# Second layer's attention in blocks of 128 tokens held in SBUF, the values' bias added on PE

## What was changed

Layer 1 is told by two units. What is done token by token goes by blocks of 128 tokens on 128 partitions, without regard to images, and four blocks make a group (18 groups, the last of 3 blocks); what is done by image stays by image. The transposed activations of all 9088 tokens (`xrT`, `bT`, `uT`) have room in SBUF. All 82 steps of every engine are written out, with no loop: step i does the values and q, k of image i+2, the scores and rotation of image i+1, the kernel times values of image i, and the parts of those groups that are due. A group's gather is issued 10 steps ahead of its first image, its norm 8, its transposes 6, its base and u 5 to 3 steps ahead.

The base, u and output projections have 512 columns or four blocks of 128. The bias of the values is added by matmuls of a row of ones with the bias row into the same PSUM bank, and ACT takes SiLU straight from PSUM; before, DVE added it. The normalisations, the residuals and q, k become ACT operations with a scale and a bias for each partition; the means and variances' powers are combined on POOL into those scales. The gather takes its row numbers and gates from `slots` and `gates`, which the routing phase now leaves in SBUF; the transposes, the copy and the store of the table to HBM are gone.

Of the new code (what it replaces stands above, and allocations, loads and stores are cut):

```diff
-L1N = 4
+LEAD, HBR = 10, 6
...
-            sp.wait_ge(s("rows_ready"), 1)
-            sp.dma_start(io["slot_gate"].rearrange("g (j p) -> j g p", p=128), rows_f[:]).then_inc(s("tables_stored"), 16)
...
+    GB = 4
+    NG = -(-NT // GB)
+    GW = GB * 128
+        wide = [ctx.enter_context(nc.psum_tensor(f"l1_wide{k}", [128, GW], F32)) for k in range(3)]
+        vps = [ctx.enter_context(nc.psum_tensor(f"l1_vps{k}", [128, 512], F32)) for k in range(2)]
+        sps = [ctx.enter_context(nc.psum_tensor(f"l1_sps{k}", [128, 512], F32)) for k in range(2)]
+        ops = ctx.enter_context(nc.psum_tensor("l1_ops", [128, 512], F32))
...
+        xrT = sb("xrT", [D, N])
+        bT = sb("bT", [D, N])
+        uT = sb("uT", [D, 2, N])
+        qT, kT = sb("qT", [D, 3, T]), sb("kT", [D, 3, T])
+        v = sb("v", [TH, 3, 2, EX])
...
+        def group_of(i):
+            return (T * (i + 1) - 1) // GW
+        def image_of(g):
+            return GW * g // T
+        def last_image(g):
+            return min(B - 1, (GW * (g + 1) - 1) // T)
+        def due(step, first_step, rel):
+            return [g for g in range(NG) if max(first_step(g), 0) + rel == step]
...
+        STEPS = range(-LEAD, B + 9)
...
         @block.gpsimd
...
+            def gather(g, b):
+                done(pool, "h2", GB * (g - 1))
                 settle(pool)
...
+            for step in STEPS:
+                for g in due(step, image_of, -LEAD):
+                    for b in range(blocks(g)):
+                        gather(g, b)
+                    if g == 0:
+                        pool.wait_ge(s("consts_loaded"), nconst)
+                for g in due(step, image_of, -7):
+                    scales_a(g)
+                for g in due(step, image_of, -5):
+                    n = blocks(g)
+                    done(pool, "hb", GB * g + n)
+                    gp.tensor_tensor(hb[:, g % HBR, :n], hb[:, g % HBR, :n], consts["b2"][:].unsqueeze(1).broadcast_to([128, n, D]), ALU.add).then_inc(s("hb2"), 1)
+                for g in due(step, last_image, 3):
+                    scales_b(g)
+                for g in due(step, last_image, 6):
+                    n = blocks(g)
+                    done(pool, "xg", g + 1)
+                    gp.tensor_tensor(xf[:, g % 2, :n], xf[:, g % 2, :n], consts["beta"][:].unsqueeze(1).broadcast_to([128, n, D]), ALU.add).then_inc(s("xf"), 1)
         @block.vector
...
+            def rotate(i):
+                done(dve, "s_done", i + 1)
+                src = sps[i % 2][:TH, :2 * T].rearrange("p (u n) -> p u n", u=2)
+                v_.tensor_tensor(r1[:], src, consts["cosT"][:].unsqueeze(1).broadcast_to([TH, 2, T]), ALU.mult)
+                v_.tensor_tensor(r2[:], src, consts["sinT"][:].unsqueeze(1).broadcast_to([TH, 2, T]), ALU.mult).then_inc(s("r12"), 1)
+                done(dve, "r12", i + 1)
+                v_.tensor_tensor(rot[:, 0], r1[:, 0], r2[:, 1], ALU.subtract)
+                v_.tensor_tensor(rot[:, 1], r1[:, 1], r2[:, 0], ALU.add).then_inc(s("rot"), 1)
+                done(dve, "rot", i + 1)
+                done(dve, "o_done", i - 1)
+                v_.scalar_tensor_tensor(kern[:, i % 2], rot[:], 0.0, rot[:], ALU.max, ALU.mult).then_inc(s("kern"), 1)
...
+            for step in STEPS:
+                if image(step + 1, step):
+                    rotate(step + 1)
+                for g in due(step, image_of, -8):
+                    residual(g)
+                    moments(h2, mv_a, pw_a, nm_a, g, "a", EPS_RMS)
+                for g in due(step, last_image, 2):
+                    n, k = blocks(g), g % 2
+                    done(dve, "out_done", g + 1)
+                    done(dve, "hb2", g + 1)
+                    if g >= 2:
+                        dve.wait_ge(r3_stored[k], 16 * (g // 2))
+                    v_.tensor_tensor(h3[:, k, :n], wide[2][:, :128 * n].rearrange("p (b d) -> p b d", b=n), hb[:, g % HBR, :n], ALU.add).then_inc(s("h3"), 1)
+                    done(dve, "h3", g + 1)
+                    moments(h3, mv_b, pw_b, nm_b, g, "b", EPS_LN)
+                for g in due(step, last_image, 5):
+                    n, k = blocks(g), g % 2
+                    done(dve, "x3", GB * g + n)
+                    v_.tensor_tensor(xf[:, k, :n], xf[:, k, :n], consts["gamma"][:].unsqueeze(1).broadcast_to([128, n, D]), ALU.mult).then_inc(s("xg"), 1)
+                if image(step, step):
+                    i = step
+                    done(dve, "o_done", i + 1)
+                    done(dve, "uT", group_of(i) + 1)
+                    part = uT[:, :, T * i:T * i + T]
+                    v_.tensor_tensor(part, ops[:, :2 * T].rearrange("p (c n) -> p c n", c=2), part, ALU.mult).then_inc(s("uo"), 1)
         @block.scalar
...
+            for step in STEPS:
+                if image(step + 2, step):
+                    i = step + 2
+                    mine = bT[:, T * i:T * i + T]
+                    done(act, "bT", group_of(i) + 1)
+                    done(act, "s_done", i - 2)
+                    a_(qT[:, i % 3], mine, ACT.Identity, bias=consts["gb"][:, 1:2], scale=consts["gb"][:, 0:1])
+                    a_(kT[:, i % 3], mine, ACT.Identity, bias=consts["gb"][:, 3:4], scale=consts["gb"][:, 2:3]).then_inc(s("qk"), 1)
+                for g in due(step, image_of, -6):
+                    done(act, "scales_a", g + 1)
+                    done(act, "xr_transposed", g - 1)
+                    settle(act)
+                    for b in range(blocks(g)):
+                        a_(xr[:, g % 2, b], h2[:, g % 2, b], ACT.Identity, bias=bx[:, g % 2, b:b + 1], scale=sx[:, g % 2, b:b + 1]).then_inc(s("xr"), 1)
+                    done(act, "h3", g - HBR + 1)
+                    for b in range(blocks(g)):
+                        a_(hb[:, g % HBR, b], h2[:, g % 2, b], ACT.Identity, bias=bh[:, g % 2, b:b + 1], scale=sh[:, g % 2, b:b + 1]).then_inc(s("hb"), 1)
+                for g in due(step, image_of, -5):
+                    w, n = GW * g, 128 * blocks(g)
+                    done(act, "xr_transposed", g + 1)
+                    a_(xrT[:, w:w + n], wide[0][:, :n], ACT.Copy).then_inc(s("xrT"), 1)
+                for g in due(step, image_of, -4):
+                    w, n = GW * g, 128 * blocks(g)
+                    done(act, "b_done", g + 1)
+                    a_(bT[:, w:w + n], wide[1][:, :n], ACT.Silu, bias=consts["b1c"][:, 2:3]).then_inc(s("bT"), 1)
+                    done(act, "u0_done", g + 1)
+                    a_(uT[:, 0, w:w + n], wide[0][:, :n], ACT.Silu, bias=consts["b1c"][:, 0:1]).then_inc(s("u0"), 1)
+                for g in due(step, image_of, -3):
+                    w, n = GW * g, 128 * blocks(g)
+                    done(act, "u1_done", g + 1)
+                    a_(uT[:, 1, w:w + n], wide[1][:, :n], ACT.Silu, bias=consts["b1c"][:, 1:2]).then_inc(s("uT"), 1)
+                if image(step + 2, step):
+                    i = step + 2
+                    done(act, "v_done", i + 1)
+                    done(act, "o_done", i - 2)
+                    a_(v[:, i % 3], vps[i % 2][:TH, :].rearrange("p (u e) -> p u e", u=2), ACT.Silu).then_inc(s("v"), 1)
+                for g in due(step, last_image, 4):
+                    k = g % 2
+                    done(act, "scales_b", g + 1)
+                    if g >= 2:
+                        act.wait_ge(xf_stored[k], 16 * (g // 2))
+                    settle(act)
+                    for b in range(blocks(g)):
+                        a_(xf[:, k, b], h3[:, k, b], ACT.Identity, bias=bc[:, k, b:b + 1], scale=pw_b[:, k, 1, b:b + 1]).then_inc(s("x3"), 1)
+                    done(act, "x3", GB * g + blocks(g))
+                    for b in range(blocks(g)):
+                        a_(h3[:, k, b], h3[:, k, b], ACT.Identity, bias=br[:, k, b:b + 1], scale=sr[:, k, b:b + 1]).then_inc(s("r3"), 1)
         @block.tensor
...
+            for step in STEPS:
+                if image(step + 1, step):
+                    i = step + 1
+                    done(pe, "qk", i + 1)
+                    done(pe, "r12", i - 1)
                     for u in range(2):
+                        ins = mm(sps[i % 2][:TH, T * u:T * u + T], kT[:, i % 3, TH * u:TH * u + TH], qT[:, i % 3], start=True, stop=True)
+                    ins.then_inc(s("s_done"), 1)
+                if image(step + 2, step):
+                    i = step + 2
+                    done(pe, "xrT", group_of(i) + 1)
+                    done(pe, "v", i - 1)
+                    for u in range(2):
+                        at = T * i + TH * u
+                        mm(vps[i % 2][:TH, EX * u:EX * u + EX], xrT[:, at:at + TH], w1[:, EX:2 * EX], start=True, stop=False)
+                        ins = mm(vps[i % 2][:TH, EX * u:EX * u + EX], consts["one"][:], consts["b1v"][:], start=False, stop=True)
+                    ins.then_inc(s("v_done"), 1)
+                for g in due(step, image_of, -6):
+                    done(pe, "u0", g)
```

(168 more changed lines are left out.)

206 lines of the change are left out of this document (26 added, 180 removed).

## The program it belongs to

```python
# h: after the first layer's attention; y, gw: the chosen expert's output of a token and its gate
h = h + y * gw                                   # h2 in the kernel
x = (h - mean) * rsqrt(var + 1e-5)               # layer norm, no weights
z = x * rsqrt(mean(x * x) + 1e-6) * norm_scale   # xr in the kernel
uv = silu(z @ W1 + b1)                           # 128 -> 640
u, v, base = split(uv, [256, 512])               # widths 256, 256, 128
q, k = base * gamma0 + beta0, base * gamma1 + beta1
qk = rope(q @ k.T / 128)                         # per image, 142 x 142, rotated along the keys
out = (u * (relu(qk) ** 2 @ v)) @ W2 + b2 + x
h = h + out                                      # h3 in the kernel
x = (h - mean) * rsqrt(var + 1e-5)
xf = (x - mean(x)) * rsqrt(var(x) + 1e-5) * gamma + beta   # to the spline tiles
r3 = h + x                                       # to the last sum
```

## Baseline

| | before |
|---|---|
| median of 3 runs | 4875.8 us (4863.63 to 4897.81) |
| profiled execution | 4870.87 us |
| its span | 4869.0 us |
| PE busy | 3080.0 us (63%) |
| DVE busy | 2703.7 us (56%) |
| POOL busy | 2084.0 us (43%) |
| ACT busy | 1805.6 us (37%) |
| mean granted PE clock | 0.686 |

### Profiler output for the unedited kernel

One profiled execution on the slowest core, in us unless ns is written; L12 is line 12 of the kernel. 1 busy time (PEld: TensorE's weight loads), 2 busy tenths in 40 slices (PEclk: granted clock), 3 DMA queues, 4 the chain that ended last, 5 costly groups with the idle time before them and its releaser, 6 DMA issues. The chain is left out here.

```text
span 4869.0 us, 67352 instructions
## 1 busy us (share of the span) xinstructions
PE 3080.0 (63%) x18427; PEld 2509.4 (52%) x18427; DVE 2703.7 (56%) x8277; ACT 1805.6 (37%) x6716; POOL 2084.0 (43%) x3351
## 2 busy tenths in 40 slices
PE   5778888888888888888874085555555521132320
PEld 2367677767777777777754075444444410122220
DVE  0045655666565555555646053656565664499981
ACT  0034444444444444534532043111111100599870
POOL 0023333333333332342330501777777603687766
PEclk9967877887787777777875587666666655555555
DMA  9600000000000000000001221001000012222214
GB/s 337 161 6 8 8 5 8 8 8 5 7 8 6 7 8 7 6 8 6 6 7 48 72 91 47 20 21 22 21 22 22 20 67 64 71 73 71 68 53 115
DMA packets 238133, 197.46 MB, mean 41 GB/s; under 512 B 37789, under 2 KB 226995, under 8 KB 233290
## 3 DMA queue, kind: packets, MB, share of 16 engines
q1 hardware_dynamic: 193306, 151.93, 10.9%
q0 software_dynamic: 27296, 19.18, 1.7%
q10 hardware_dynamic: 17344, 23.63, 1.4%
HBM read 130.97 MB, written 65.68 MB: 40 GB/s over the span
## 5 line engine op out<-in xcount | busy, mean ns | idle before, releaser
L383 POOL TENSOR_SCALAR l_rstd<-l_mv 71x2 f32<-71x2 f32 x192 | 39.5, 206 | 1123.7 <-DVE l_mv L441 1118.6
L697 PE MATMUL l_ps<-l_c_ident,l_P 114*71 114x114 f32 x2560 | 422.3, 329 | 123.2 <-DVE l_P L464 101.3
L697 PEld LDWEIGHTS l_ps<-l_c_ident,l_P 114*71 114x71 f32 x2560 | 360.3, 186 | 185.6 <-DVE l_P L464 127.9
L1496 ACT ACTIVATE f_pieces<-f_hn,f_shift,f_slope 128x128 f32<-128x128 f32 x1088 | 428.8, 486 | 0.0
L1468 POOL TENSOR_SCALAR f_pieces<-f_hn,f_slope,f_shift 128x128 f32<-128x128 f32 x850 | 378.2, 466 | 0.0
L470 ACT ACTIVATE l_PT<-l_ps 71x342 f32<-71x342 f32 (+1 forms) x512 | 178.7, 404 | 380.3 <-PE l_ps L697 379.9
L455 DVE TENSOR_REDUCE l_nb<-l_ps 114x3 f32<-114x426 f32 (+1 forms) x512 | 239.8, 519 | 115.1 <-PE l_ps L690 100.6
L686 PE MATMUL l_ps<-l_kT,l_q 64*114 64x142 f32 x1280 | 294.7, 401 | 10.0 <-DVE l_PT L470 9.9
L470 DVE COPY l_PT<-l_ps 71x342 f32<-71x342 f32 (+1 forms) x512 | 202.2, 444 | 166.0 <-PE l_ps L697 162.9
L631 ACT ACTIVATE l_P<-l_ps,l_nb,l_rq 114x142 f32<-114x142 f32 x640 | 288.8, 476 | 13.5 <-DVE l_nb L544 13.5
L686 PEld LDWEIGHTS l_ps<-l_kT,l_q 64*114 64x114 f32 x1280 | 253.9, 263 | 44.2 <-issue 43.7
(11 more groups left out here) (266 smaller groups left out, 8446.0 us busy)
## 6 DMA issues: line engine op xcount, KB each, us to landing
pt_x<-in_x SPq DMA_DIRECT2D x24, 1568.0 KB
f_w<-in_f_w SPq DMA_DIRECT2D x136, 144.5 KB
sorted<-pt_zeros ACTq DMA_DIRECT2D x13, 1024.0 KB
l_h<-h SPq DMA_DIRECT2D x128, 71.0 KB
f_x<-sorted SPq DMA_DIRECT2D x34, 256.0 KB
y<-f_y SPq DMA_DIRECT2D x34, 256.0 KB
f_x<-sorted SPq DMA_DIRECT2D x80, 64.0 KB
y<-f_y SPq DMA_DIRECT2D x80, 64.0 KB
```

Source lines behind the costliest of these rows:

```text
L697: ins = tr(ps[l][:TH, bank, CR * i:CR * i + CR], P[:, l, c0 + i, TH * khalf:TH * khalf + TH], ident[:CR, :CR])
L1496: return a_(dst, src, ACT.Identity, scale=a, bias=b)
```

## Measured

Run time went down by 10.9%.

The kernel went from 4886.8 us to 4355.6 us (medians of four runs each), a ratio of 0.891 with a 95% interval of 0.885 to 0.897. The profiled execution took 4332.75 us, the shortest of the four; the others took 4351.8 to 4371.7.

The account below looks back on a forecast made before the run. PE was taken as the bound: 64 images at 7.3 us are 467 us, plus some 45 us filling and emptying, so the stage takes 512 us instead of 895. Forecast 4505 us, range 4430 to 4620.

Parts of the forecast that it names:

- The main cause: Second layer: waits among four images' stages pace it at 13.5 us an image; afterwards the busiest engine, PE, sets the pace.
- The step that failed: the clock: Second layer: PE as the bound is granted a clock of 0.75 to 0.8, giving 6.5 to 6.9 us an image.
- The sum: PE's work per image in the second layer, added over its matmul groups and transposes: 8.35 us at the old clock.
- The other engines: Second layer, per image: DVE (VectorE) falls to about 4.3 us, ACT (ScalarE) rises to about 4, POOL (GpSimd) falls to about 4.5.
- uneven steps: Second layer: uneven steps bring the image from 6.5 to 6.9 us to 7.3 us.
- the slot table: Its store to HBM is gone; named with the kernel's 365 to 385 us saving, with no time of its own.
- Filling and emptying: Start and end of the second layer's stage: some 45 us on top of 467 us for 64 images.
- The side that did not come: Second layer: in-order waits, one output bank and uneven group work stretch steps to 14 us, kernel 4920 us; slower: chance 0.03.

## Afterwards

### Why the prediction was wrong in size and right in direction

**The main cause, right in part.** The kernel is 531 us faster because PE (TensorE) no longer waits in the second layer for GpSimd's queue and the hand-overs behind it, and is granted nearly its full clock there. An image takes 5.41 us instead of 13.33, which is 499 of the 538 us between the two profiled executions. In the old layer PE was busy for 7.6 us of 13.3 us an image (56.7% from 3100 to 3800), in the new one for 5.2 of 5.4; GpSimd was busy for 9.8 us and is now for 3.3. The prediction said that the old layer was paced by waits from engine to engine, that the new order reaches for results made a step earlier, and that PE's own work would set the pace. The last is shown: with every one-row bias matmul done twice an image takes 1.6 us longer. The first holds in part: most of the old round was GpSimd's own queue of work (below).

That the order matters was tested in one place of the new kernel. With every engine's work kept, and only the scores of an image put right ahead of its kernel times values instead of one image earlier, an image takes 11.02 us and the kernel 4664.4 us instead of 4355.6, from one run. This is not that wait's share of the gain. PE waits 1.95 us an image for the rotated scores in that kernel; in the old one it was 1.1 us, and the longest wait, 3.4 us an image, stood ahead of the transposes, where PE waited for VectorE and VectorE for GpSimd's powers. The old kernel with the new order and nothing else was not run, so how the gain is shared between the order and the shorter queues stays open.

**The step that failed: the clock.** The sum took 8.35 us of PE work an image at the old clock and scaled it to a clock of 0.75 to 0.8, for 6.5 to 6.9 us (from the 0.64 that it names this comes to 6.7 to 7.1; 6.5 to 6.9 goes with an old clock of 0.62). The trace had shown 0.94 at 82% busy just ahead of the layer, and the prediction took less than that for a PE it called the bound. The new layer was granted 0.97 to 0.98 with PE 96 to 97% busy. The work in the sum was nearly right as a whole: 8.35 us at 0.64 is 5.5 us at 0.97, against the 5.2 measured. Two of its terms were small: 1.5 us each for the values and for the bias would be 1.0 at 0.97, and their matmuls took 1.2 and 1.3. The groups of matmuls overlap (268 us of them in 232 us of busy PE), which makes up for it. The other engines came out shorter than forecast, VectorE 3.5 us, ScalarE 3.6 and GpSimd 3.3 an image where 4.3, 4 and 4.5 were put, and none of them is the pace.

**A second term: uneven steps.** The prediction added 0.4 to 0.8 us an image, for 7.3 us. PE idles 0.2 us an image, nearly all of it ahead of the transposes, for ScalarE's normalised tokens (8.0 us in 240). The pace was 5.41 us instead of 7.3, which is 120 us over 64 images; the forecast of 4505 us is 150 above the measured 4355.6.

**A term put at nothing: the slot table.** The prediction named the table's store but gave it no time. With the table kept in SBUF, the layer's first gather comes 1.0 us after its memset instead of 26.9. Filling and emptying were sized well: from the first gather to the last store of xf the stage took 394 us, of which 48 are not 64 times 5.41, where 45 were forecast.

**How wait and clock go together.** With the scores put right ahead of their use, the idle time of PE grew by only 1.7 us an image (17.3% of 11.02 against some 3.5% of 5.41), and PE's busy time grew by 3.9 us (9.1 against 5.2) for the same matmuls, at a granted clock of 0.59. So two thirds of what this wait cost is not idle time but slow matmuls, and a sum that adds up waits finds only a third. By the same account the change's 7.9 us an image are 5.6 of idle time and 2.3 of shorter busy time, though PE has the bias to add as well. The ratio is not fixed. With less of GpSimd's work in the old kernel, 1.6 us less idle time went with an image 1.7 us shorter. Nor does PE's idle share give the clock: the kernel without the bias leaves PE idle 17% too, and is granted 0.89. What in PE's work made the difference between 0.59 and 0.89 stays open. The Trainium skill says on "TensorE: Matmul & The Clock Gate", Part 1: The HAM clock gate, that "the default state is throttled, and activity releases the throttle". The new layer, with 0.97, and the old one, with 0.61 to 0.64, agree with that; the kernel with the bias added twice shows, below, that a PE without a gap is not always granted the full clock.

**The bias on PE.** The prediction did not ask what PE would do without the one-row matmuls. Alone in the old kernel they changed nothing (ratio 1.0003): GpSimd had the same work there, 511 us in 700. In the new one, with the bias back on VectorE the kernel took 4388.3 us, not told apart from 4355.6 by the intervals (0.892 to 0.903 against 0.885 to 0.897), with PE 76% busy and a clock of 0.84. This half of the change is not where the gain came from. Left out on every engine, the bias gives back 40 us by the medians, at the edge of what the intervals tell apart, and an image takes 4.95 us; done twice, it costs 71 us.

**Missed: GpSimd's queue.** The prediction named the waits for GpSimd's powers but took them as hand-overs in a round of stages. With three of GpSimd's wide adds cut to 2 columns in the old kernel, the layer took 107.6 us less. GpSimd's busy time fell from 9.8 to 8.1 us an image and the image by just as much, 13.33 to 11.65: the old pace followed GpSimd's queue, which stood still only for 95 us in 700, waiting for VectorE. In the new kernel GpSimd is busy 3.3 us an image. The adds that were cut make up a fifth of the gain. The gathers, which held the queue for 4.8 us an image and in the new kernel for 1.5, may be worth more: one of 128 rows held GpSimd for 1.13 us in the mean, one of 71 rows for 1.86. They were not tried apart, nor were the rest of the offloaded work and the deeper lookahead.

**The side that did not come.** In-order waits over four engines and one output bank could have stretched a step past 13.5 us. The wait of PE for the output bank does not show in the new kernel; it shows, at 16 us in 250, once the bias is back on VectorE, and at 16 us in 200 once the bias is left out.

### What to carry to other kernels

Where PE waits a little in every round, put the granted clock into the sum for both states, and not the wait alone. Here a wait put in cost 3.3 times its idle time, and one cut out gave back little more than its own. Do not read the clock off PE's busy share: at 82 to 83% busy, stretches of this one program were granted 0.94, 0.89 and 0.59. Where you forecast that PE is the bound, let the range reach to the full clock.

Issue what another engine must transform (here scores for a rotation) a whole step before its result is used, and fill the step with work that needs nothing new. Look at the whole in-order queue of the engine that is waited for, and not only at the operation that ends the wait. Once PE is the pace, work moved onto it costs its full length (the bias twice); where PE idles 43% of the time, it was free.

### What the runs showed of the hardware that was not expected

The clock can be halved with no gap in PE's record. With the bias added twice, PE is busy for all of the 200 us from 3100 to 3300 (the ends of matmuls are modelled, but in the stretch shown they follow each other without idle time), and still (windows of 2 us, PE alone: length, busy, clock, DMA share, GB/s):

```profile
3202.00:3204.00 2.00, 2.00 (x12) 0.85 0.05 12
3204.00:3206.00 2.00, 2.00 (x9) 0.50 0.13 33
3206.00:3208.00 2.00, 2.00 (x6) 0.50 0.43 117
...
3214.00:3216.00 2.00, 2.00 (x19) 1.00 0.44 128
```

The clock is at its lower level, 1.2 GHz, for some 10 us in which PE works without a pause, and then back at 2.4 GHz. Over the 200 us the granted clock is 0.84. The two kernels that gained one-row matmuls both lost clock: 0.97 to 0.84 here, and 0.61 to 0.64 down to 0.56 in the old kernel, whose PE was at the same time busier (80% against 57%). Whether the one-row matmuls are the reason was not isolated: full-height matmuls in their place were not tried, and the new kernel, which has them once, is granted 0.97. The Trainium skill, on "Trainium Kernel Development and Optimization", Performance Expectations, calls matmul busy time "a bad metric" of how close a kernel is to its roofline. The runs agree: PE was 83% busy with the scores right ahead of their use, at 11.02 us an image, and 83% busy without the bias, at 4.95 us.

A gather of 128 rows took GpSimd less time than one of 71: 1126 ns a piece in the new layer (54.1 us for 48) against 1860 ns in the old one (191.6 us for 103). The old gathers took their row numbers from 71 partitions, the new ones from 128. With fewer and shorter gathers among its work GpSimd was busy 3.3 us an image (61%) where the forecast had about 4.5 of 7.3. What makes the difference was not tried.
